# Second cross attention: the weighting products of the key tiles issued in groups of two

### Which function is being tuned?

```python
def _L1_xattn_ref(x, context, mask, W_q, W_k, W_v, W_o, b_o):
    q = (x @ W_q).reshape(b, n, HEADS, DIM_HEAD)
    k = (context @ W_k).reshape(b, j, HEADS, DIM_HEAD)
    v = (context @ W_v).reshape(b, j, HEADS, DIM_HEAD)
    sim = jnp.einsum('bihd,bjhd->bhij', q, k) * scale
    sim = jnp.where(mask[:, None, None, :], sim, max_neg)
    attn = jax.nn.softmax(sim, axis=-1)
    out = jnp.einsum('bhij,bjhd->bihd', attn, v).reshape(b, n, INNER)
    return out @ W_o + b_o
...
x = x + jnp.tanh(g_xattn[1]) * _L1_xattn_ref(_layernorm(x, axis=-1), ctx_768, mask_BxS2_bk0, L1_xattn_W_q, L1_xattn_W_k, L1_xattn_W_v, L1_xattn_W_o, L1_xattn_b_o)
```

### What was edited?

TensorE issued the weighting of tile T0 - 1 after the scores and jobs of every tile T0. Now it issues none after an even tile, and after an odd tile those of T0 - 2 and T0 - 1, one behind the other. The other engines' programs and all buffers are as before.

```diff
@@ -1347,7 +1347,9 @@
                 while done < until[T0]:
                     job(done)
                     done += 1
-                if T0 >= 1:
+                if T0 % 2 == 1:
+                    if T0 >= 2:
+                        weigh(T0 - 2)
                     weigh(T0 - 1)
             weigh(TILES - 1)
             job(done)
```

### What did one profiled run look like?

One profiled execution on the slowest core, in us unless ns is written; L12 is line 12 of the kernel. 1 busy time (PEld: TensorE's weight loads), 2 busy tenths in 40 slices (PEclk: granted clock), 3 DMA queues, 4 the chain that ended last, 5 costly groups with the idle time before them and its releaser, 6 DMA issues. The chain is left out here.

```text
span 3434.4 us, 38931 instructions
## 1 busy us (share of the span) xinstructions
PE 2658.2 (77%) x15252; PEld 888.1 (26%) x15252; DVE 2348.9 (68%) x3168; ACT 1517.4 (44%) x1619; POOL 59.7 (2%) x87
## 2 busy tenths in 40 slices
PE   5016788888888888869678999989999999449826
PEld 4001111111111111137322323323333333212214
DVE  3019888888888886021458988978988985436373
ACT  2000377677776777913313444444444445114401
POOL 0000000000000000000100000000000000000000
PEclk8555799999999999979867999999999999657758
DMA  2530000000000000010320000000000000110001
GB/s 95 73 75 0 0 1 1 1 1 1 1 1 1 1 1 1 1 58 1 135 97 1 1 20 24 1 4 23 21 4 20 24 7 1 36 57 1 9 0 31
DMA packets 40045, 71.30 MB, mean 21 GB/s; under 512 B 6593, under 2 KB 25641, under 8 KB 37785
## 3 DMA queue, kind: packets, MB, share of 16 engines
q1 hardware_dynamic: 36985, 44.04, 3.9%
q10 hardware_dynamic: 1728, 11.41, 2.0%
q0 software_dynamic: 1152, 13.37, 1.0%
HBM read 45.43 MB, written 23.29 MB: 20 GB/s over the span
## 5 line engine op out<-in xcount | busy, mean ns | idle before, releaser
L599 DVE TENSOR_REDUCE cmax<-maxps 128x2 f32<-128x986 f32 (+1 forms) x1112 | 967.8, 920 | 133.5 <-PE maxps L538 124.3
L622 ACT ACTIVATE probs<-scores 128x1024 f32<-128x1024 f32 (+1 forms) x816 | 788.3, 1021 | 421.0 <-PE scores L550 420.5
L1444 ACT ACTIVATE probs<-scores,pen 128x1024 f32<-128x1024 f32 (+1 forms) x408 | 454.9, 1115 | 578.4 <-PE scores L1318 560.4
L538 PE MATMUL maxps<-K,Q 50*128 50x493 bf16 x1664 | 446.0, 408 | 199.9 <-DVE cmax L599 199.6
L1403 DVE TENSOR_TENSOR sums<-sums,probs 128x1024 f32<-128x1024 f32 (+1 forms) x400 | 486.4, 1216 | 52.8 <-ACT probs L1444 49.4
L1384 DVE TENSOR_REDUCE cmax<-maxps 128x1 f32<-128x493 f32 (+1 forms) x682 | 503.1, 775 | 23.2 <-PE maxps L1298 19.6
L1332 PE MATMUL acc<-probs,Vs 128*64 128x512 f32 (+1 forms) x1632 | 447.8, 627 | 0.8 <-ACT probs L1444 0.8
L562 PE MATMUL acc<-probs,V 128*9 128x512 f32 (+1 forms) x3264 | 438.9, 610 | 4.0 <-ACT Oraw L612 3.3
L550 PE MATMUL scores<-Q,K 50*128 50x512 bf16 (+1 forms) x1632 | 340.1, 391 | 10.9 <-ACT probs L622 7.6
L538 PEld LDWEIGHTS maxps<-K,Q 50*128 50x128 bf16 x1664 | 114.7, 96 | 465.2 <-DVE cmax L599 441.1
L1298 PE MATMUL maxps<-k,q 64*128 64x493 bf16 x832 | 182.2, 400 | 41.2 <-DVE cmax L1384 29.8
(11 more groups left out here) (233 smaller groups left out, 1909.1 us busy)
## 6 DMA issues: line engine op xcount, KB each, us to landing
v_dram<-vb SPq DMA_DIRECT2D x12, 1024.0 KB, 4.1
K<-k_parts_dram ACTq DMA_DIRECT2D x12, 800.5 KB
Vs<-v_dram POOLq DMA_DIRECT2D x4, 1664.0 KB, 6.9
Vs<-v_dram POOLq DMA_DIRECT2D x4, 1600.0 KB, 6.6
ctx_sb<-in_ctx SPq DMA_DIRECT2D x2, 2400.0 KB
k_parts_dram<-k_parts SPq DMA_DIRECT2D x12, 384.0 KB, 2.7
e_w<-in_L_ffn_w SPq DMA_DIRECT2D x16, 256.0 KB, 5.7
o_dram<-O_stage SPq DMA_DIRECT2D x8, 256.0 KB, 2.1
```

The lines of the kernel that those rows point to most:

```text
L538: ins = nc.tensor.matmul(mp[:, bank_of(k) + n - n0, 0:MW], Q2[r, 2 * g + b, q0:q0 + P], K2[r, 2 * g + b, k0:k0 + MW], start=True, stop=True)
L599: nc.vector.tensor_reduce(cmax[:, u % 2, n:n + w], mp[:, bank_of(k):bank_of(k) + w, 0:MW], AX.X, ALU.max).then_inc(maxed, 1)
L622: nc.scalar.activation(probs[0:kn, T0 % 2, 2 * b:2 * b + 2, :], sp2[0:kn, n % 2, :, :], ACT.Exp, scale=scale).then_inc(probs_ready, 1)
L1444: nc.scalar.activation(probs[0:kn, T0 % PROBS, :, :], sp2[0:kn, T0 % 2, :, :], ACT.Exp, bias=T["pen"][0:kn, 1, t:t + 1], scale=scale).then ...
```

### How fast was the old version?

| what | value |
|---|---|
| median of 3 runs | 3434.31 us |
| profiled execution, own time | 3436.21 us |
| its span | 3434.4 us |
| TensorE matmul busy | 2658.2 us (77%) |
| VectorE busy | 2348.9 us (68%) |
| ScalarE busy | 1517.4 us (44%) |
| score products of the second cross attention, first and last start | 1838.2 and 2926.4 us |
| mean granted TensorE clock | 0.863 |

### What happened to the run time?

The kernel now needs 0.62% more time.

| | before | after |
|---|---|---|
| median | 3431.57 us (4 runs, 3427.07 to 3436.33) | 3456.96 us (4 runs, 3453.12 to 3464.26) |
| ratio | | 1.0062, 95% interval 1.0040 to 1.0084 |
| profiled execution, own time | 3436.21 us | 3453.12 us |
| its span | 3434.4 us | 3451.3 us |
| VectorE busy | 2348.9 us | 2353.0 us |

What follows compares the result with a forecast made beforehand. TensorE was taken to set the pace narrowly, with VectorE nearly as full. From 3434 us, minus 3 (first seven units), minus 8 (last unit), plus 2 (unit borders) gave 3425 us, range 3400 to 3450.

Steps and rivals of the forecast that it cites:

- TensorE saves up to 0.33 us a pair: Per two tiles, fewer switches between scores and weighting: about 0.12, 0.11 and 0.10 us, up to 0.33 us saved.
- the 0.21 us of streaming for two maxima: Two maxima ahead of a weighting take 0.31 us for 0.21 of streaming, so another 0.10 us saved a pair.
- The last unit gives minus 8 us: Last unit, which has no maxima: 25 pairs at 0.33 us saved give minus 8 us.
- At three unit borders: A pair's second weighting waits for ScalarE's copy of the accumulator: 3 x 0.7 us, plus 2 us.
- VectorE was put at 2.38 us a tile: VectorE's two maxima about 1.16 us and running sum 1.22, together 2.38 us beside TensorE's 2.3 to 2.35.
- In the first seven units nearly all of the saving is given back: In odd tiles TensorE waits 0.2 to 0.3 us a pair for a job buffer; net minus 3 us.
- The minus 3: Estimated net change over all seven units with maxima, after the odd-tile wait: minus 3 us.
- free again 1.5 us after its issue: VectorE empties the even tile's second job buffer about 0.25 + 1.16 + 0.1 = 1.5 us after issue.
- the 1.2 to 1.3 us I gave it: Time after which TensorE would come back for the odd tile's second job, hence a 0.2 to 0.3 us wait.
- The strongest way to the other side: VectorE starves, tiles with three maxima or key projections wait longer: 27 us more, about 3452 us; slower by over 0.2%: 0.22.

### Why was the prediction wrong?

The forecast was 3425 us, 9 us less than the 3434 us it was reckoned from; measured were 3456.96 us, against 3431.57 us for the kernel before beside it, ratio 1.0062 (1.0040 to 1.0084).

Main cause: in the seven units that carry row maxima, TensorE now waits in most odd tiles for VectorE to empty the two PSUM places for jobs (43.4 us in 127 waits, before 13.1 us in 6), and that costs more than the switches saved. 115 pairs of tiles with maxima only lost 30.3 us. With the grouping kept and only the even tiles' maxima issued ahead of their scores, the kernel took 3425.77 us, 0.9956 (0.9932 to 0.9981) of the kernel before; with a fourth probability buffer instead it stayed at 1.0058. A smaller part lies elsewhere: the seven pairs that hold a unit's transposed shift lost 8.5 us, and in the first of them the granted clock was 0.50 during both weightings; how much of the 8.5 us is the clock's stays open. The clock does not explain the 115 pairs. From 1849 to 1869 us, where every second pair lost 0.4 us, it was 1.00, and with the fourth probability buffer, where the shift product of 7 tiles of 408 had the long record of the lower clock, against 15, they lost the same 30.3 us.

- TensorE saves up to 0.33 us a pair by fewer switches between scores and weighting: right. Where no maxima interfere, in the last unit, pairs went from 4.30 to 3.96 us. Beside maxima 0.28 us was seen: with VectorE's reductions halved a pair took 4.41 us, against 4.69 before the change, though the odd tile's second maximum still came 0.07 us late. One part of it was not well founded: the 0.21 us of streaming for two maxima is not half of two records of 0.37. But maxima and the first score product behind them do take 0.44 us (1854.89 to 1855.33) where they took 0.31 + 0.34, so the part came out. The Trainium skill's page "TensorE: Matmul & The Clock Gate", section "The mechanism", has weight loads overlap running products only where the row groups differ. The trace agrees only in part: ahead of the scores that follow a weighting (all 128 rows) the weight load starts after an idle 0.81 us, but the load for the second score pass starts at 1855.10, while the first pass on the same two row halves, started at 1854.92, still runs.
- The last unit gives minus 8 us: right. It gave 8.1 us, and with the grouping in that unit alone the kernel took 0.9966 (0.9943 to 0.9989) of the time before.
- At three unit borders the second weighting of a pair waits for ScalarE's copy of the accumulator, plus 2 us: right. The wait was 0.74 us at each, and the nine pairs around these borders lost 2.4 us in all. It was not the only thing there: TensorE also waited 1.41 us for the last running sum ahead of the total's products, 0.53 before, and the weightings behind had longer records (1.06 instead of 0.59).
- VectorE was put at 2.38 us a tile beside TensorE's 2.3 to 2.35: misread. By the distance between starts two maxima take 1.16 us and the sum 1.13, together 2.29.
- In the first seven units nearly all of the saving is given back by a wait of 0.2 to 0.3 us, net minus 3 us: this is the step that failed. From tile 0 to tile 356 the kernel lost 33.5 us. The mechanism was named rightly, its size was not. The minus 3 did not even follow from its own terms: 0.33 less 0.2 to 0.3, times 178 pairs, is 5 to 23 us won. The wait itself was much longer. I took the second place of the even tile to be free again 1.5 us after its issue, as if VectorE were idle at that moment. It was in the middle of the running sum and began 0.58 us after the issue (1854.89 to 1855.47) instead of 0.25 us, and the whole way back took 1.88 us (1854.89 to 1856.77). TensorE for its part came back earlier than the 1.2 to 1.3 us I gave it: a tile's two maxima use the two halves of the array's rows and start together, so it needed both places 1.14 us after the issue (1856.03), and even a way back of 1.5 us would have cost 0.36. With each maximum released by its own reduction, the first came 0.16 us late and the second 0.58 us after it. The weighting started at 1857.08 instead of at 1856.03 + 0.31 = 1856.34: 0.74 us lost, not 0.2 to 0.3. Taking off the 0.34 saved leaves 0.40; measured were 0.41 (4.69 to 5.10). In the other pairs of unit 0 with maxima only it was 0.02 to 0.48 us, over all 115 such pairs 0.26. The reckoning had no term for the clock either: the seven pairs with the transposed shift lost 1.2 us each.
- The strongest way to the other side was put at 3452 us: VectorE starves in the long stretch of two weightings and a score, and tiles with a third maximum or a key projection wait longer. Part of that happened. VectorE's waits for maxima went from 19.6 us in 14 to 38.7 us in 109 instances, and the time came within 5 us. But pairs with a third maximum in a tile lost less than the others (0.23 us against 0.28), and the key projections had no part in it: pairs with one won 3.4 us in all. That the sum came so near is partly luck.

The other thing behind the reckoning is that there was little to win in those units even without the wait. VectorE's work of a pair is 4.58 us, as the grouped kernel with three one-bank places shows, where VectorE has no gap in such a pair; before the change the pair took 4.69. Over all 115 pairs with maxima only, 0.34 us each would have been 39 us. The kernel before took 554.0 us for them, the grouped one with the even maxima moved ahead 549.8, the grouped one with three places 549.5: 4 to 5 us were to be had. With three places the seven units are 2.5 us shorter grouped than ungrouped; the large gain of that edit, ratio 0.9901 without grouping, comes from the key projections, whose wait for a place fell from 28.9 to 0.6 us.

### What carries over to other kernels?

Grouping one kind of product on TensorE also bunches the other kinds, so ask of each buffer ring how much time its consumer now has between two visits, and count the consumer's other work in that time, not only its latency. Where two engines are within some per cent of each other (here 4.69 and 4.58 us a pair), a saving on one buys little more than the difference, and here it was lost because the handover was two deep. After bunching, look also at what follows each long wait: two weightings at the lower clock cost 3.61 us, at the full one 1.87. Group where the second engine has slack (here the last unit alone, 0.9966), or move the handed-over work so that it stays evenly spaced (0.9956).

### What did the runs show of the hardware?

- Two weightings back to back take 1.87 us, where one followed by scores takes 1.00; the second costs 0.87.
- Two products on the two halves of the rows start together, and the weighting follows 0.31 us later. Released singly, 0.58 us apart, they had the weighting 0.31 us behind the second and 0.89 us behind the first (1856.19 to 1857.08).
- Scores issued right behind maxima start 0.03 us after the maxima's start (1854.89 and 1854.92) and their second product follows at 1855.33, 0.44 us after the maxima. A first score product behind a weighting took 0.34 us to the second.
- Behind a wait of 2.37 us for VectorE the granted clock was 0.50 (1951.7 to 1955.3 us), and two weightings took 3.61 us.
